# Pieces for the last blocks of the first sparse sum, earlier clears, and rare rows handled block by block

## The chip, the cores and the metric

The kernel runs on one core of a Trainium2 chip. The metric is the device time of one execution in microseconds, from the host's single launch. Engines are TensorE (PE; PEld is its weight load), VectorE (DVE), ScalarE (ACT), GpSimd (POOL) and SyncE (SP). Each has its own instruction queue, and they meet only through semaphores. DMAs issued from SP, ACT and POOL share 16 DMA engines.

## The reference

A network of four graph layers and four expert layers over 3125 nodes with 256 features, all in f32. The change touches the preparation of the edges and the first graph layer:

```python
dst = jnp.minimum((3125 * jax.random.uniform(key, (50000,)) ** 2.0).astype(jnp.int32), 99999)
_o = jnp.argsort(dst, stable=True)
src, dst = src[_o], dst[_o]
edge_weight = jax.random.uniform(key, (50000,), jnp.float32, 0.0, 1)
...
def _spmm(edge_src, edge_dst, edge_val, dense):
    msgs = dense[edge_src] * edge_val[:, None]
    return jax.ops.segment_sum(msgs, edge_dst, num_segments=N_NODES)
# first graph layer, x normalized: relu(spmm(x @ W1) + b1), then elu(spmm(h @ W2) + b2)
```

The 50000 edges are sorted by destination, and small destinations are the most frequent: the share of edges below node d is sqrt(d / 3125). Later graph layers use only how often a pair of nodes is joined (the count), or the transposed graph.

## The kernel before

**Tables.** The sparse sums are made dense. A table in HBM, `table_pairs`, holds for each (source, destination) the sum of weights and the count of edges, 8 bytes. It is stored in seven blocks of destinations: six of 512 columns (`CUT`) and one of 128, of which 53 are used (`BLOCKS` = 7, `TILES` = 25 tiles of 128 sources, NP = 3200). `clear_pairs` (L226) zeroes it with 50 DMAs of 1600 KB from the tile `zero`, each waiting for the last, in the order of the blocks (8 per wide block); `clear_back` (L249) zeroes the transposed table with 25 more.

**Merging.** The edges lie in 49 lines (`LINES`) of 1024, in the sorted order. A first `nc.Block` makes constants (POOL, then DVE casts), loads the edges (`load_edges`, L202: DVE blanks `edge_i` and `edge_w`, then SP issues six DMAs) and x. A barrier of all engines ends it. In the second, `turn_edges` (L279) turns the edges to columns and computes on DVE `bound`: for each block of destinations, how many scatters must have landed before the block is complete, and how many clears the first lines need. DVE there also fills `pick`, a selector of 49 x 128 columns of which `merge_edges` (L384) makes rows on PE. `merge_edges` compares edges within and across units of 512 and adds up equal ones, in 98 units on PE, DVE and ACT. `spread_edges` (L547) on POOL scatters each line of sums into the table with 8 indirect DMAs with add: 27 lines (`BUILT`) in this stage, 22 in the next. Lines before the 18th (`EARLY`) need only the clears that `bound` names, the others all of them. At the block's end is a barrier again.

**First sum (l0a).** `dense_layer` (L704) computes sum = h^T x table. For each block of destinations it goes through 25 parts (`parts`), one per tile of sources: SP loads a part of the table (128 x 512 pairs, 512 KB) into a ring of 12 slots (`abuf`), PE makes two matmuls of it into `sum_psum` (each is two records in the trace, as f32 is), and DVE takes the largest count of the part (`peaks`). A slot is used again when `used` and `peaked` have passed. Ahead of a block SP waits until `bound[b]` scatters have landed; ahead of the sixth and the seventh, all 49 lines. After a block ACT copies the sum (`gathered`), and PE multiplies it by the weights (`project`) within the next block, after its fifth part (`AHEAD`). The gates of a recurrent unit (`gru`) are computed on PE, DVE and ACT ahead of blocks 3 and 4.

**Second sum (l0b).** The same table and the same loop, with 16 slots. DVE also adds up the counts (`count`), and ACT casts them to f16 (`cast`) and stores them (`store`) in `table_counts` for later layers. Where a row of sources has a count above 2048, f16 does not hold it: such rows ("rare") are ranked (`rare_rows_dve` L1012, `rare_rows_pe` L1046), gathered from the table for all seven blocks (`rare_rows_pool` L1069), narrowed (`rare_rows_act` L1058), and what the narrowing lost is kept in `peel.rest`. All of this stands ahead of the loops of PE, ACT and DVE. POOL then scatters 13 lines of the transposed table. The lines that decide what waits for what:

```python
if landed is not None and q == 0:                                   # SP, L747
    for half in range(2):
        sp.wait_ge(landed[half], needed[b] if b < BLOCKS - 1 else 16 * UNIT * LINES)
...
if peel is not None:                                                # ACT, L772
    rare_rows_act(nc, k, act, peel)
...
pe.wait_ge(k.bounds_ready, 1)                                       # PE, L419, ahead of all merging
```

## Time and profile before

| what | value |
|---|---|
| three runs | 3514.41, 3514.07, 3508.93 us; median 3514.07 |
| the profiled execution | 3507.7 us, span of the core 3505.6 us |
| busy share of PE, DVE, ACT, POOL | 77%, 41%, 27%, 49% |
| granted TensorE clock, mean | 0.89 of full |
| start up to the first merging matmul | 0 to 53.8 us |
| merging and 27 lines of scatters | 53.8 to 472.8 us |
| first sum, l0a | 472.8 to 880.9 us |
| second sum, l0b | 880.9 to about 1230 us |

Times in the rows are from the start of the span. A timeline row is: start, length, engine, line of the kernel, operation, what is written <- what is read, shape, number merged (a row of several runs from the first's start to the last's end), and in brackets the idle time of the engine just before, with what ended it. "SPq" rows are issues of DMAs, not their transfer.

### The profile page before, as it was taken

What the parts mean: (1) busy time and instruction counts of PE and PEld (TensorE: products, weight loads), DVE (VectorE), ACT (ScalarE), POOL (GpSimd) and SP (SyncE); (2) the same over time, 40 slices, a digit from 0 to 9 for tenths busy, and PEclk for the clock granted to TensorE, in tenths of its full rate; (3) what the DMA queues carried; (4) which work ended last, traced back from release to release, by engine and by line L of the source; (5) the groups of instructions that cost most, each with busy time, mean ns of one, the idle gap of its engine ahead of it and who ended that gap; (6) DMA issues with size and microseconds to landing.
All of it is one profiled execution on the core that took longest, in us unless ns stands there. A gap on an engine that the chain in (4) does not pass through costs nothing. (4 is left out here: it accounts for less than half of the span.)

```text
span 3505.6 us, 44946 instructions
## 1 busy us (share of the span) xinstructions
PE 2716.8 (77%) x14264; PEld 1648.5 (47%) x14265; DVE 1452.7 (41%) x4756; ACT 936.1 (27%) x2265; POOL 1726.7 (49%) x1269
## 2 busy tenths in 40 slices
PE   2344468988799957579989959699879799967991
PEld 1122223444344546544545545344479455557981
DVE  8899952443355462452330153431233300061226
ACT  3899920000243322330110011030134300012323
POOL 2888878881486016788188216488010300014545
PEclk9999999999899959889999955599889899968995
DMA  7999877765899626654154134454000444318994
GB/s 268 299 287 295 284 241 202 206 189 188 298 369 327 220 73 218 201 116 91 33 121 91 31 114 140 130 122 89 18 27 0 129 128 126 94 40 295 344 338 133
DMA packets 444104, 605.99 MB, mean 173 GB/s; under 512 B 167007, under 2 KB 346337, under 8 KB 433940
## 3 DMA queue, kind: packets, MB, share of 16 engines
q1 hardware_dynamic: 287828, 532.66, 43.6%
q0 software_dynamic: 130896, 50.61, 12.0%
q10 hardware_dynamic: 25200, 20.49, 1.7%
q8 instruction: 91, 1.49, 0.2%
q14 instruction: 89, 0.73, 0.1%
HBM read 423.29 MB, written 180.32 MB: 172 GB/s over the span
## 5 line engine op out<-in xcount | busy, mean ns | idle before, releaser
L565 POOL DMA_INDIRECT table_t<-sums,index_from x392 | 637.1, 1625 | 227.8 <-issue 118.6
L565 POOL DMA_INDIRECT table_pairs<-sums,index_to x392 | 608.2, 1552 | 190.7 <-issue 119.3
L882 PE MATMUL sum_psum<-abuf,y 128*128 128x512 f32 (+1 forms) x1400 | 566.3, 564 | 71.2 <-DMA abuf<-table_pairs 50.1
L1190 PE MATMUL sum_psum<-abuf,pieces 128*128 128x512 f16 (+1 forms) x3150 | 614.9, 353 | 5.3 <-DVE pieces L1235 5.3
L882 PEld LDWEIGHTS sum_psum<-abuf,y 128*128 128x128 f32 x1400 | 253.4, 193 | 373.1 <-issue 298.0
L1190 PEld LDWEIGHTS sum_psum<-abuf,pieces 128*128 128x128 bf16 x3150 | 277.7, 98 | 312.1 <-DVE pieces L1235 6.2
L1730 POOL DMA_INDIRECT m_x_xin<-tokens,gather_i x178 | 173.9, 977 | 278.4 <-POOLq L1492 225.1
L882 PE MATMUL sum_psum<-abuf,acc 128*128 128x512 f32 (+1 forms) x700 | 293.5, 583 | 4.8 <-DMA abuf<-table_pairs 4.8
L1736 POOL DMA_INDIRECT results<-m_x_yo,land_i x178 | 175.2, 984 | 206.3 <-DVE m_x_yo L1851 136.4
L1800 PE MATMUL m_x_hp<-m_x_xt,m_x_wa 128*128 128x128 f32 (+1 forms) x1720 | 256.4, 301 | 23.3 <-DMA m_x_wa<-in_L_ffn_w_dram 7.2
L1786 PE MATMUL m_x_yp<-m_x_wb,m_x_h 128*128 128x256 f32 (+2 forms) x860 | 252.8, 427 | 14.9 <-ACT m_x_h L1829 10.9
L1829 ACT ACTIVATE m_x_h<-m_x_hp,m_x_b1t 128x128 f32<-128x128 f32 (+1 forms) x430 | 130.5, 367 | 475.3 <-PE m_x_hp L1800 468.9
L445 PE MATMUL merge_psum<-part,acc 128*128 128x6 bf16 x980 | 71.1, 167 | 239.8 <-DVE pass_on L519 133.6
L1800 PEld LDWEIGHTS m_x_hp<-m_x_xt,m_x_wa 128*128 128x128 f32 (+1 forms) x1720 | 222.2, 199 | 45.8 <-issue 30.0
L445 PEld LDWEIGHTS merge_psum<-part,acc 128*128 128x128 bf16 x980 | 57.0, 105 | 323.0 <-issue 320.7
L882 PEld LDWEIGHTS sum_psum<-abuf,acc 128*128 128x128 f32 x700 | 131.2, 203 | 162.6 <-issue 157.0
L821 ACT ACTIVATE gathered<-sum_psum 128x512 f32<-128x512 f32 (+1 forms) x42 | 20.5, 540 | 693.8 <-PE sum_psum L882 693.7
L469 ACT ACTIVATE away<-row_psum,edge_key 128x512 f32<-128x512 f32 x291 | 180.2, 703 | 62.0 <-PE row_psum L431 61.5
L489 DVE SCALAR_TENSOR_TENSOR acc<-row_psum,edge_key,acc 128x128 bf16<-128x128 f32 (+3 forms) x392 | 192.2, 546 | 1.1 <-PE row_psum L425 1.1
L1786 PEld LDWEIGHTS m_x_yp<-m_x_wb,m_x_h 128*128 128x128 f32 (+1 forms) x860 | 162.2, 208 | 49.5 <-issue 35.9
L473 ACT ACTIVATE acc<-away 128x512 bf16<-128x512 f32 x291 | 181.8, 652 | 0.0
L1851 DVE TENSOR_TENSOR m_x_yo<-m_x_yp,acc 128x256 f32<-128x256 f32 x122 | 51.8, 425 | 294.7 <-PE m_x_yp L1786 294.7
(425 smaller groups left out, 3544.6 us busy)
## 6 DMA issues: line engine op xcount, KB each, us to landing
abuf<-table_pairs SPq DMA_DIRECT2D x300, 512.0 KB, 7.5
table_pairs<-zero SPq DMA_DIRECT2D x50, 1600.0 KB
abuf<-table_counts SPq DMA_DIRECT2D x90, 640.0 KB, 4.4
table_t<-zero SPq DMA_DIRECT2D x25, 1600.0 KB, 5.6
abuf<-table_t SPq DMA_DIRECT2D x150, 256.0 KB, 2.6
m_x_wa<-in_L_ffn_w_dram SPq DMA_DIRECT2D x65, 512.0 KB, 5.0
m_x_wb<-in_L_ffn_w_dram SPq DMA_DIRECT2D x65, 512.0 KB, 6.6
table_counts<-peeled ACTq DMA_DIRECT2D x150, 128.0 KB, 8.1
```

Of the source, the lines that this page charges most:

```text
L445: mm = nc.tensor.matmul(to, k.same[:, u % 2, at(j) + i * P:at(j) + (i + 1) * P], k.part[:, g, c.start + j, :], start=(j == i), stop=(u == ...
L469: nc.scalar.activation(k.away[:, j, :], next_rows(u + 1), ACT.Abs, bias=column(k.edge_key, u, j), scale=-1.0).then_inc(apart, 1)
L473: nc.scalar.activation(k.later[:, u % 3, j, :], k.away[:, j, :], ACT.Relu, bias=1.0, scale=-1.0, accum_out=column(k.more, u, j)).then_inc( ...
L489: nc.vector.scalar_tensor_tensor(k.same[:, u % 2, at(j):at(j + 1)], own_rows(u)[:, 0:(j + 1) * P], column(k.edge_key, u, j), k.mask[:, (BL ...
L565: nc.gpsimd.indirect_dma_start(table[:, :], bass.IndirectOffsetOnAxis(ap=index[:, g, j:j + 1], axis=0), k.sums[:, g, j, 0:width], None, co ...
L882: mm = nc.tensor.matmul(k.sum_psum[:, b % 2, f, 0:n], h[:, c, f * P:(f + 1) * P], operand(i % ring, c - q * QUART, n), start=(c == 0), sto ...
L1190: mm = nc.tensor.matmul(k.sum_psum[:, b % 2, f, 0:n], pieces[:, v, c, f * P:(f + 1) * P], k.abuf[:, i % RING_HALF, c - g * AHEAD, 0:n], st ...
L1730: nc.gpsimd.indirect_dma_start(xin[:, c % ROUND, :], None, tokens, bass.IndirectOffsetOnAxis(ap=k.gather_i[:, c:c + 1], axis=0))\
L1736: nc.gpsimd.indirect_dma_start(results, bass.IndirectOffsetOnAxis(ap=k.land_i[:, d:d + 1], axis=0), yo[:, d % ROUND, :], None).then_inc(la ...
L1786: mm = nc.tensor.matmul(y_psum[:, u % 2, 0:D], h[:, u % 2, f, :], w, start=(f == 0), stop=(f == FB - 1))
L1800: mm = nc.tensor.matmul(h_psum[:, u % 2, f * P:(f + 1) * P], wa[:, u % W, b, f * FP:(f + 1) * FP], xt[:, u % 2, b * P:(b + 1) * P], start= ...
L1829: ins = nc.scalar.activation(h[:, u % 2, f, :], h_psum[:, u % 2, f * P:(f + 1) * P], func, bias=b1t[:, bass.ds(e * FB + f, 1)])
```

## The change

1. *Start.* `blanks` puts the blanks of the edges on POOL, ahead of the constants, and the zero tile first on DVE. `picks` moves the filling of `pick` from DVE to ACT. The two blocks become one, so the barrier between them goes; PE waits for `picked` ahead of the merging.
2. *Clears.* The 8 clears of block 0 come before the load of x, and two may be in flight, over two semaphores. The other 42 stay one at a time.
3. *Pieces.* In l0a block 4 is taken in two pieces of 256 columns and block 5 in four of 128, each with a bound of its own (11 bounds in all); the sixth block no longer waits for all lines at its first column. A piece has its 25 parts.
4. *Rare rows.* In l0b PE ranks ahead of part 3 and names ahead of part 5. ACT and DVE handle one block's rare rows within that block, after its 15th part; POOL gathers block 0 and 1 first, then one block every third line.

```diff
+PIECES = {BLOCKS - 3: ((0, 2 * P), (2 * P, 2 * P)), BLOCKS - 2: tuple((j * P, P) for j in range(SPAN))}
+STARTS = [(b, lo) for b in range(BLOCKS) for lo, _ in PIECES.get(b, ((0, CUT),))]
+LIMITS = len(STARTS)
...
+def blanks(nc, k, block):
...
+    @block.gpsimd
+    def _(pool):
+        nc.gpsimd.memset(k.edge_i[:], NP - 1).then_inc(k.edge_blank, 1)
+        nc.gpsimd.memset(k.edge_w[:], 0.0).then_inc(k.edge_blank, 1)
+
+    @block.vector
+    def _(dve):
+        nc.vector.memset(k.zero[:], 0.0).then_inc(k.zero_blank, 1)
...
+def picks(nc, k, block):
...
+        nc.gpsimd.memset(k.pick[:], 0.0).then_inc(k.picked, 1)
...
+        act.wait_ge(k.picked, 1)
+        act.wait_ge(k.const_cut, 3)
+        for at, scale in ((0, 1.0), (HIGH, 4096.0)):
+            own = slice(at, at + LINES)
+            nc.scalar.activation(k.pick[own, :, :], k.ident[own, own].unsqueeze(2).to_broadcast([LINES, LINES, P]),
+                                 ACT.Copy, scale=scale).then_inc(k.picked, 1)
...
+                if b and done:
+                    sp.wait_ge(k.cleared[1 - done % 2], 16 * ((done + 1) // 2))
+                if done >= 2:
+                    sp.wait_ge(k.cleared[done % 2], 16 * (done // 2))
+                sp.dma_start(table[at:at + n, :].rearrange("(p n) a -> p (n a)", p=P), k.zero[:])\
+                    .then_inc(k.cleared[done % 2], 16)
...
-        link(nc.vector.tensor_scalar(k.limit[:], k.count[0:1, 0:BLOCKS], float(CUT), float(CUT), ALU.mult, ALU.add))
+        for j, (b, lo) in enumerate(STARTS):
+            width = dict(PIECES.get(b, ((0, CUT),)))[lo]
+            nc.vector.memset(k.limit[:, j:j + 1], float(b * CUT + lo + width)).then_inc(link_sem, 1)
...
+        pe.wait_ge(k.picked, 3)
         pe.wait_ge(k.bounds_ready, 1)
...
+        if beside is not None:
+            beside(pool, 0)
+            beside(pool, 1)
         for g in range(first, first + lines):
...
+            if beside is not None and g > first and (g - first) % 3 == 0:
+                beside(pool, 1 + (g - first) // 3)
...
-    parts = [(b, q) for b in blocks for q in range(TILES // QUART)]
-    per_block = TILES // QUART
+    parts = [(b, q, lo, n) for b in blocks for lo, n in (cuts or {}).get(b, ((0, columns(b)),))
+             for q in range(TILES // QUART)]
...
+        return whole[:, :, 2 * lo:2 * (lo + width)]
...
-                if b == 0:
-                    needed = [sp.value_load(k.bound[0:1, j:j + 1], min_val=16 * UNIT, max_val=16 * UNIT * LINES)
-                              for j in range(BLOCKS - 1)]
+                if b < BLOCKS - 1:
+                    j = STARTS.index((b, lo))
+                    needed = sp.value_load(k.bound[0:1, j:j + 1], min_val=16 * UNIT, max_val=16 * UNIT * LINES)
...
-        if peel is not None:
-            rare_rows_act(nc, k, act, peel)
...
             if q == TILES - 1:
-                act.wait_ge(peel.rare_ready, BLOCKS)
+                act.wait_ge(peel.rare_ready, b + 1)
...
-                for q in range(AHEAD, TILES):
+                for q in range(AHEAD, 3 * AHEAD):
                     cast(b, q)
+                rare_narrow_act(nc, k, act, peel, b)
+                for q in range(3 * AHEAD, TILES):
+                    cast(b, q)
...
-        if peel is not None:
-            rare_rows_pe(nc, k, pe, peel)
...
+            if peel is not None:
+                rare_rows_pe(nc, k, pe, peel, i)
...
-                    mm = nc.tensor.matmul(k.sum_psum[:, b % 2, f, 0:n], h[:, c, f * P:(f + 1) * P],
+                    mm = nc.tensor.matmul(k.sum_psum[:, b % 2, f, lo:lo + n], h[:, c, f * P:(f + 1) * P],
...
+                blanks(nc, k, block)
                 constants(nc, k, block)
                 load_edges(nc, k, block, a)
+                picks(nc, k, block)
+                clear_pairs(nc, k, block, pairs, 0, 1)
                 load_x(nc, k, block, a["x"])
-            with nc.Block() as block:
-                clear_pairs(nc, k, block, pairs)
+                clear_pairs(nc, k, block, pairs, 1, BLOCKS)
```

Three places of the order, first DVE at the start, before: the blanks of `edge_i` and `edge_w`, the barrier, and the filling of `pick` up to the first copies of turned edges.

```order
L210 MEMSET edge_i 128x1024
L211 MEMSET edge_w 128x1024
L212 MEMSET zero 128x3200
...
L291 MEMSET pick 128x3136
L294 CAST edge_f<-edge_i 128x1024 [waits edges_in_78]
L297 TENSOR_REDUCE ends<-edge_f 128x1 [waits edge_given_83]
L298 TENSOR_REDUCE ends<-edge_f 128x1
L299 TENSOR_SCALAR edge_h<-edge_f 128x1024
L300 TENSOR_SCALAR pick<-ident 49x6272 [waits edge_link_85]
L303 TENSOR_SCALAR pick<-ident 49x6272
L308 TENSOR_SCALAR spare<-lane 128x1 x8
```

And now, DVE from its first instruction; `count` and `ident_b` are the first and the last of the constants' casts.

```order
L113 MEMSET zero 128x3200
...
L163 CAST count<-count_i 128x128 [waits const_row_79]
...
L172 CAST ident_b<-ident 128x128 [waits const_cut_78]
...
L325 CAST edge_f<-edge_i 128x1024 [waits edges_in_80]
L328 TENSOR_REDUCE ends<-edge_f 128x1 [waits edge_given_86]
L329 TENSOR_REDUCE ends<-edge_f 128x1
L330 TENSOR_SCALAR edge_h<-edge_f 128x1024
L332 TENSOR_SCALAR spare<-lane 128x1 [waits edge_link_88]
L332 TENSOR_SCALAR spare<-lane 128x1 x7
L339 COPY edge_src<-row_psum 128x392 [waits edge_turned_87]
```

The two blanks, the barrier and the three writes of `pick` have left DVE.

SP in l0a, from block 4 to the end of block 6, before (128x1024 is one part of 512 pairs):

```order
L762 DMA abuf<-table_pairs 128x1024 [waits l0a_used_131,l0a_peaked_140,pairs_laid1_102,pairs_laid0_101]
L762 DMA abuf<-table_pairs 128x1024 [waits l0a_peaked_140,l0a_used_131] x24
L762 DMA abuf<-table_pairs 128x1024 [waits l0a_used_131,l0a_peaked_140,pairs_laid1_102,pairs_laid0_101]
L762 DMA abuf<-table_pairs 128x1024 [waits l0a_peaked_140,l0a_used_131] x24
L762 DMA abuf<-table_pairs 128x256 [waits l0a_used_131,l0a_peaked_140,pairs_laid1_102,pairs_laid0_101]
L762 DMA abuf<-table_pairs 128x256 [waits l0a_peaked_140,l0a_used_131] x24
```

And now, SP for block 4 and the first two pieces of block 5; the last two and block 6 follow in the same form. TENSOR_LOAD is the load of a bound into a register.

```order
L790 TENSOR_LOAD bound
L790 ISA x2
L801 DMA abuf<-table_pairs 128x512 [waits l0a_used_134,l0a_peaked_143,pairs_laid1_105,pairs_laid0_104]
L801 DMA abuf<-table_pairs 128x512 [waits l0a_peaked_143,l0a_used_134] x24
L790 TENSOR_LOAD bound
L790 ISA x2
L801 DMA abuf<-table_pairs 128x512 [waits l0a_used_134,l0a_peaked_143,pairs_laid1_105,pairs_laid0_104]
L801 DMA abuf<-table_pairs 128x512 [waits l0a_peaked_143,l0a_used_134] x24
L790 TENSOR_LOAD bound
L790 ISA x2
L801 DMA abuf<-table_pairs 128x256 [waits l0a_used_134,l0a_peaked_143,pairs_laid1_105,pairs_laid0_104]
L801 DMA abuf<-table_pairs 128x256 [waits l0a_peaked_143,l0a_used_134] x24
```

Each piece is 25 loads of its width, with a bound and a wait on the landed lines (`pairs_laid`) ahead of its first.

PE at the seam of l0a and l0b, before:

```order
L848 MATMUL out_psum<-weight,gathered 53x256 x2
L2450 UNCONDITIONAL_BRANCH
L831 UNCONDITIONAL_BRANCH
L1050 MATMUL rare_psum<-ln_work,before 128x25
L1051 MATMUL rare_psum<-ln_work,ones 128x25
L1054 MATMUL rare_psum<-where,sel 128x2 x25
L882 MATMUL sum_psum<-abuf,acc 128x512 x60
L848 MATMUL out_psum<-weight,gathered 128x256 x8
L858 MATMUL tally_psum<-ones,tally 128x1 x4
```

And now:

```order
L2500 UNCONDITIONAL_BRANCH
L870 UNCONDITIONAL_BRANCH
L920 MATMUL sum_psum<-abuf,acc 128x512 x6
L1093 MATMUL rare_psum<-ln_work,before 128x25
L1094 MATMUL rare_psum<-ln_work,ones 128x25
L920 MATMUL sum_psum<-abuf,acc 128x512 x4
L1099 MATMUL rare_psum<-where,sel 128x2 x25
L920 MATMUL sum_psum<-abuf,acc 128x512 x50
L884 MATMUL out_psum<-weight,gathered 128x256 x8
L894 MATMUL tally_psum<-ones,tally 128x1 x4
L920 MATMUL sum_psum<-abuf,acc 128x512 x50
```

Six matmuls of the sum (three parts) now stand ahead of the ranking, and four more (two parts) ahead of the naming, the 25 matmuls of `sel`.

## Rows read from the trace of the kernel before

**Rows 1.** Timeline of all engines, the start, to the first merging matmul.

```profile
5.43 0.91 DVE L210 MEMSET edge_i<- 128x1024 int32 x1 [0.49 <-DVE ident_b L138]
...
7.45 0.40 SPq L220 DMA_DIRECT2D edge_i<-in_src_dram  x1
...
16.29 48.77 SPq L243 DMA_DIRECT2D table_pairs<-zero  x9
17.01 2.67 DVE L291 MEMSET pick<- 128x3136 uint32 x1 [6.25 <-PEq L2381]
19.60 0.63 DVE L294 CAST edge_f<-edge_i 128x1024 f32<-128x1024 int32 x1
...
23.24 6.68 DVE L300 TENSOR_SCALAR pick<-ident 49x6272 f16<-49x6272 f32 x1
...
51.06 0.50 DVE L356 TENSOR_TENSOR inside<-limit,lowest 1x343 f32<-1x343 f32 x1
...
53.57 0.14 DVE L367 TENSOR_SCALAR bound<-bound_f 1x1 int32<-1x1 f32 x1
...
53.77 1.03 PE L425 MATMUL row_psum<-edge_h,pick 113*128 113x512 f16 x2 [29.55 <-DVE bound L367]
```

**Rows 2.** Timelines of GpSimd and VectorE, first scatter and end of the merging.

```profile
65.70 1.77 POOL L565 DMA_INDIRECT table_pairs<-sums,index_to  x1 [61.21 <-DVE index_from L533]
...
471.33 0.16 DVE L533 TENSOR_TENSOR index_from<-spot_from,score 128x8 int32<-128x8 f32 x1
...
472.80 1.54 POOL L565 DMA_INDIRECT table_pairs<-sums,index_to  x1 [7.15 <-POOLq L2385]
```

**Rows 3.** Timelines of PE and GpSimd in the first sum.

```profile
739.77 1.03 PE L1379 MATMUL gru_bank<-gru_wht,gru_ht 128*128 128x256 f32 x4
748.21 12.13 PE L882 MATMUL sum_psum<-abuf,y 128*128 128x512 f32 x20 [7.41 <-DMA abuf<-table_pairs]
...
811.23 11.39 PE L882 MATMUL sum_psum<-abuf,y 128*128 128x512 f32 x20 [11.43 <-DMA abuf<-table_pairs]
...
825.91 38.33 PE L882 MATMUL sum_psum<-abuf,y 128*128 128x512 f32 x100
...
877.04 1.85 PE L848 MATMUL out_psum<-weight,gathered 128*53 128x256 f32 x4 [0.41 <-ACT gathered L821]
...
801.91 1.55 POOL L565 DMA_INDIRECT table_pairs<-sums,index_to  x1 [0.30 <-issue]
```

**Rows 4.** Timelines of all engines and of PE, first 90 us of the second sum.

```profile
881.90 77.21 SPq L762 DMA_DIRECT2D abuf<-table_pairs  x40
886.18 0.47 DVE L1021 TENSOR_REDUCE ln_work<-peaks 128x25 f32<-128x175 f32 x1 [6.44 <-DMA rows<-in_L_gnn_b_dram]
...
889.41 3.49 DVE L1031 TENSOR_TENSOR sel<-ln_work,count 128x3200 bf16<-128x3200 f32 x1
...
893.64 30.94 PE L882 MATMUL sum_psum<-abuf,acc 128*128 128x512 f32 x64
...
923.49 1.22 ACT L790 ACTIVATE peeled<-abuf 128x512 f16<-128x512 f32 x2
...
968.37 45.25 PE L882 MATMUL sum_psum<-abuf,acc 128*128 128x512 f32 x100
```

**Rows 5.** Rates of narrow work: PE timeline, PE groups by form, SP timelines.

```profile
3190.07 1.95 PE L1800 MATMUL m_x_hp<-m_x_xt,m_x_wa 128*128 128x128 f32 x16
3191.85 1.89 PE L1786 MATMUL m_x_yp<-m_x_wb,m_x_h 128*128 128x256 f32 x8
3193.58 0.38 PE L1776 MATMUL m_x_tp<-ident,m_x_xin 128*128 128x128 f32 x2
...
L1800 PE MATMUL m_x_hp<-m_x_xt,m_x_wa 128*128 128x128 f32 x1496 | 194.0, 281 | 16.8 <-DMA m_x_wa<-in_L_ffn_w_dram 7.2 <-DMA m_x_wb<-in_L_ffn_w_dram 6.4 <-issue 2.8
...
862.10 10.55 SPq L762 DMA_DIRECT2D abuf<-table_pairs  x14
...
868.69 3.43 SPq L762 DMA_DIRECT2D abuf<-table_pairs  x7
```

More of the change, by code:

```diff
@@ L544, in merge_edges, with spread_edges @@
     k.taken = taken
-def spread_edges(nc, k, block, laid, table, index, width, first, lines, begin=0, ready=None, last=False):
+def spread_edges(nc, k, block, laid, table, index, width, first, lines, begin=0, ready=None, last=False,
+                 beside=None):
     each = UNIT * 16
@@ L567, in _ @@
                         k.sums[:, g, j, 0:width], None, compute_op=ALU.add).then_inc(laid[half], 16)
+        if beside is not None:
+            for b in range(2 + (lines - 1) // 3, BLOCKS):
+                beside(pool, b)
         if last:
@@ L716, in dense_layer @@
     blocks = range(BLOCKS)
-    parts = [(b, q) for b in blocks for q in range(TILES // QUART)]
-    per_block = TILES // QUART
+    parts = [(b, q, lo, n) for b in blocks for lo, n in (cuts or {}).get(b, ((0, columns(b)),))
+             for q in range(TILES // QUART)]
+    upto = [sum(1 for part in parts if part[0] <= b) for b in blocks]
     prepared = s["normed"]
@@ L885, in _ @@
             mm.then_inc(s["used"], 1)
[L886 removed]
+            if (q + 1) * QUART == AHEAD and lo == 0:
                 if b:
@@ L965, in _ @@
                     count(b, c)
-            if peaks is not None and b < len(blocks):
-                for c in range(AHEAD):
-                    peak(b, c)
+            mine = [i for i, part in enumerate(parts) if part[0] == b] if peaks is not None else []
+            for i in mine[0:AHEAD]:
+                peak(i)
             if b:
@@ L2409, in some @@
             done[0] += groups
-            return lambda block: spread_edges(nc, k, block, [k.sem(f"back{first}_{half}") for half in range(2)], back, k.index_from, 1, first, groups,
-                                              first, None, True)
+            return lambda block, beside=None: spread_edges(
+                nc, k, block, [k.sem(f"back{first}_{half}") for half in range(2)], back, k.index_from, 1, first, groups,
+                first, None, True, beside)
         def layer(name, table, finish, h, weight=None, weight_in=None, meanwhile=lambda block: None, rows_in=(),
```

188 lines of the change are left out of this document (92 added, 96 removed).

## The prediction

> **What bounds the kernel now.** The page lists busy shares of a program with many stages, and no engine is busy throughout, so I left it early. The diff touches only the first quarter of the span: the start, the first sum (layer l0a) and the start of the second (l0b). For these I read the timelines of all engines, and asked in each stretch what lets the next stage begin.
>
> The start [rows 1]. The merging of edges begins with the first PE matmul at 53.77 us, and that waits for VectorE's last bound (53.57). VectorE's chain can be followed backwards: edge_f at 19.60, and in the middle two selections into pick of 6.68 us each. The edges were asked for only at 7.45, after VectorE had blanked their tiles, and the clearing of the table began at 16.29, in a block of its own behind an all-engine barrier.
>
> The end of the first stage [rows 2]. GpSimd's 27 lines of scatters run from 65.70 with a start every 1.85 us, and end at 465.65. VectorE finishes merging at 471.49, and GpSimd goes on at 472.80. So merging, not scattering, ends the stage, and 7.15 us of GpSimd are idle there.
>
> The first sum [rows 3]. From 472.80 to 803.46 GpSimd lays 22 lines, 15.0 us each with small stalls. PE must wait for a bound of landed lines before each block of 512 columns. The destinations are sorted, and the share of edges below node d is sqrt(d/3125) by the reference, which gives bounds of 20, 28, 35, 40, 45 and 49 lines for blocks 0 to 5. PE stands idle 7.41 us ahead of block 4 and 11.43 ahead of block 5, and begins both slowly: the first 20 records of block 5 took 11.39 us, where 100 such records in l0b took 45.25 [rows 4], so 9.05 for 20. It is PE that comes last in l0a, behind GpSimd's last line.
>
> The second sum [rows 4]. Its loads are issued from 881.90. PE's first sum matmul is at 893.64, behind the ranking of the large counts. ScalarE's first cast is at 923.49, behind all seven gathers of the rare rows. The ring of 16 cannot turn over without the casts, and PE reaches the second block's steady run only at 968.37.
>
> **The change, part by part.** *Start.* The two blank memsets of the edges go to GpSimd, ahead of its constants, so the six edge loads can be issued at about 2.8 instead of 7.45. GpSimd's constants move back by two memsets of the size of the 0.91 us ones, 1.9 us in all, and VectorE's casts end near 7. The edges should have landed by about 8: 2.1 us of issue and 3 of landing. The barrier and the pick memset (2.67) are gone from VectorE's way. Its chain from edge_f to the last bound took 34.1 us (19.60 to 53.71). Out go 13.4 for the two selections, in come about 1.7: ten more tiny memsets and three operations of 539 elements instead of 343, which cost 0.50 [rows 1]. This gives 22.4, so the merging starts at 30 to 31 instead of 53.77: **23 us sooner**. If the edges land 5 us later than I think it is 18.
>
> What must keep up: ScalarE now fills pick, two passes of 6272 elements. No such pass is in the trace; VectorE's took 6.68. At that length, started near 9 behind the memset and the load of the table, they end at 22 to 24, under the 30. Were each 4 us longer, PE would begin to wait for them; at 8 us longer, the lower end of this term, it is 15. The first 8 clears must have landed for GpSimd's first scatter, now wanted at 42. Nine were issued in 48.77 us beside the load of x [rows 1], so about 6 each; from 5 on even that ends at 53. With two in flight and x behind them I expect 4 to 5 each, 37 to 45. A delay up to 2.9 us is free: 27 lines then end at 445.1 + 2.9, while the merging ends at 448.0. x is wanted at merging unit 12, at 80, and lands long before. The next thing late in this stage is GpSimd itself.
>
> *First sum.* PE finishes the second gru at 740.80 [rows 3]; less 23 that is 717.8. Block 4's first half needs line 42, landed at about 699 − 23 = 676, so its loads are in the ring when PE comes: the 7.41 of idle and the slow start are gone. What a narrow matmul costs is the question. The rows of the last FFN [rows 5] show weights of the same 128x128 and the same f32: 16 records of 128 columns between starts 3190.07 and 3191.85, so 0.111 each, and 8 of 256 columns in 1.73, so 0.216 [rows 5]; wide ones are 0.452 (45.25 over 100) [rows 4]. So halves and quarters cost PE about what the whole does: block 4 takes 200 x 0.216 + 3.5 for the projection = 46.7, to 764.5. Block 5 is 400 x 0.111 + 3.5 = 47.9 by PE. By SP's issue it is slower: seven parts of 128 KB took 3.43 us, 0.52 from start to start [rows 5], of which about 12 are issued ahead: 46 us and 3 of landing, and a load of a bound ahead of each piece, to which I give 2 in all. Block 5 ends near 814. Its bounds are lines 46, 47, 48 and 49, landed by 781: PE reaches the last piece at 802, so no piece waits. From block 5's end to the end of the layer it took 16.9 us (862.0 to 878.9); it stays so. l0a ends at 831 instead of 878.9, of which 23 are the shift and **25 are new; I take 23**, for the turns of ring, VectorE and SP that the sum holds to be perfect. Bounds: 27 if SP keeps PE's pace, and about 0 if the parts come at 0.75 us, the pace of 14 narrow parts of block 6 (10.55 us), whose ring was held by VectorE [rows 5].
>
> *Trainium skill.* Four narrow records cost as much as a wide one, 0.444 against 0.452 [rows 4, 5]. "TensorE: Matmul & The Clock Gate", section Back-to-back issue gap, gives about 81 ns at 128 columns and 131 at 512, so a narrow one costs 62% of a wide one; block 5's PE work would become 45.3 x 2.47 = 112 us and the time about 3518, an estimate. These f32 rows speak against it.
>
> *Second sum.* PE may begin when the first part has landed: the row loads ahead of it had by 886.18, so 887. It does three parts, the two rank matmuls, two parts, the naming, and goes on. VectorE needs the ranks for its chain to sel (3.49), so part 5 may wait about 2 us. Thirty parts at 1.81 are 54.3; 1.4 for the rare matmuls, 2 for sel, 2.4 for a slow start (11.39 against 9.05) and 4.3 for project and tally give 951.4 against 968.37: **16 us** saved. ScalarE's casts (0.61 each) [rows 4] have no rare rows ahead of them until part 15, and the stall in the ring goes. What is queued behind the moved waits: 10 casts behind the one narrowing per block, whose gather was issued more than 10 us earlier; GpSimd's scatters behind a gather every third line. Seven gathers of about 1 us move among 13 lines that end far before the layer: free. If the 16 loads of 512 KB set the pace, or PE waits for sel for 6 us, it is 9; with no slow start 19.
>
> **Sum.** −23 − 23 − 16 = −62. Behind l0b nothing is changed, and PE was the last to finish in both sums, so all of it should arrive. The profiled execution took 3507.7 (span 3505.6), the three runs 3508.93 to 3514.41; I set the sum against their median 3514.07: **3452 us**, of which a profile would show 3446.
>
> **Rivals.**
> (a) *The pieces are held by their loads.* 100 small loads with strided rows of 1 KB beside the scatters; the pace of 0.75 us per part [rows 5] gives 75 us for block 5 instead of 51, and the layer gains nothing but the shift: 3475. For it: SP's 0.52 is already over PE's 0.444. Against: in the narrow block SP was waiting for VectorE, not for data.
> (b) *The start gives less.* Clears at 6 us each end at 53, and the scatters begin 11 us later than the sum has them: 2.9 are free, so the term is 15 and the time 3460. For it: no row shows clears two deep. Against: x shared the engines with the first of those nine.
> (c) *Slower: narrow matmuls cost their own length.* Records of 128 columns have a mean length of 281 ns [rows 5]. If they followed each other at that length, since each waits for its own weights, block 5 would be 400 x 0.281 = 112 us instead of 44, and block 4 at no less 56 instead of 43: 81 us more, against 62 gained, 3533. It turns to a loss from 0.25 us per record of both blocks: 600 x 0.25 is 62 over the 88 of the sum. Against it stand 16 starts in 1.78 us. The skill's rule above is this mechanism, milder.
> (d) *The change does not reach the end*: a later stage gives the time back, for instance by a lower granted clock or GpSimd's scatters for the later table. Nothing behind l0b waits for anything that l0a sets; 3510.
>
> **How the numbers follow.** Forecast 0.60 (3438 to 3464); (a) 0.15; (b) 0.16; (c) 0.04; (d) and other nulls 0.05. The range holds the forecast, (b) and (a): 3438, which is the sum with all upper ends (24, 27, 19) and 6 of drift in the median, to 3482. A measurement can hardly tell less than 0.2% (7 us). Faster 0.92, same 0.03, slower 0.05.
>
> **What would show it.** First merging matmul at 30 to 31; first scatter at 42 to 46; l0a's scatters resuming near 450. In PE's rows of l0a no idle time ahead of blocks 4 and 5, granted clock 1.00, and 100 narrow records in 11 to 13 us. PE's first matmul of l0b within 6 us of SP's first load there, and the ScalarE casts right behind. I would be wrong if the narrow records stood apart waiting for loads, if the merging waited for pick, or if the first scatter waited for the clears beyond 45.

## The result and the profile after

| | before | after |
|---|---|---|
| median of four runs, us | 3513.82 | 3464.17 (3463.91 to 3470.91) |
| span of the profiled execution, us | 3505.6 | 3462.2 |
| first merging matmul, us of the span | 53.77 | 33.24 |
| scatters go on behind the merging (for l0a) | 472.80 | 452.80 |
| last projection of l0a | 877.04 | 848.39 |
| second block of l0b in its steady run | 968.37 | 923.40 |
| loads of the later dense sum with two weights | 2756.01 | 2712.43 |

The ratio is 0.9864 (95%: 0.9852 to 0.9876), 50 us less by the medians, 43 by the two profiled executions. The forecast of 3452 is 12 us below the measured time, which lies in the range of 3438 to 3482, at the upper edge of the part (3438 to 3464) that belongs to the forecast alone. By the stages the gain is 20.0 (start), 8.7 (l0a) and 16.3 (l0b), 45.0 in all. The sum had 23, 23 and 16.

**Start.** Timelines of SyncE, GpSimd, VectorE, ScalarE and TensorE of the kernel after (start, duration, line, operation, count, idle before it and what ended it), against [rows 1]:

```profile
2.66 0.40 SPq L248 DMA_DIRECT2D edge_i<-in_src_dram  x1
...
4.84 25.61 SPq L275 DMA_DIRECT2D table_pairs<-zero  x8
...
14.98 15.46 SPq L275 DMA_DIRECT2D table_pairs<-zero  x5
...
5.71 5.33 POOL L120 MEMSET pick<- 128x6272 f16 x1 [0.23 <-POOL acc L155]
...
5.48 0.21 DVE L164 CAST count_b<-count_i 128x128 bf16<-128x128 int32 x1
...
5.68 5.39 DVE L166 CAST order<-order_i 128x50 bf16<-128x50 int32 x1
5.78 5.34 DVE L167 CAST blank<-blank_i 128x66 f32<-128x66 int32 x1
5.88 5.26 DVE L168 CAST where<-count_i 128x25 bf16<-128x25 int32 x1
...
11.74 0.69 DVE L325 CAST edge_f<-edge_i 128x1024 f32<-128x1024 int32 x1 [0.25 <-DVE ident_b L172]
...
11.07 10.88 ACT L128 ACTIVATE pick<-ident 49x6272 f16<-49x6272 f32 x2 [4.22 <-POOL pick L120]
...
33.24 1.01 PE L453 MATMUL row_psum<-edge_h,pick 113*128 113x512 f16 x2 [16.90 <-DVE bound L394]
...
45.16 1.77 POOL L599 DMA_INDIRECT table_pairs<-sums,index_to  x1 [33.43 <-DVE index_from L561]
```

The edges are asked for at 2.66 as forecast. The last five of the eight clears (the second row, of a window of its own) start every 3.8 us. The first scatter goes out at 45.16, inside the 42 to 46 of the forecast, and what it waits for is VectorE's index, not a clear. ScalarE's two passes of 5.4 us end far ahead of the first merging matmul. But three casts of at most 66 elements each take 5.3 us and end, all of them, with GpSimd's memset of pick at 11.04. The cast of the edges, which has nothing to do with pick, stands in line behind them.

**l0a.** Timeline of TensorE from the end of the second gru, against [rows 3]:

```profile
721.32 1.03 PE L1423 MATMUL gru_bank<-gru_wht,gru_ht 128*128 128x256 f32 x4
722.18 4.69 PE L920 MATMUL sum_psum<-abuf,y 128*128 128x256 f32 x20
726.72 1.89 PE L884 MATMUL out_psum<-weight,gathered 128*128 128x256 f32 x8
733.32 3.47 PE L884 MATMUL out_psum<-weight,gathered 128*128 128x256 f32 x8 [4.71 <-DVE acc L947]
736.62 43.23 PE L920 MATMUL sum_psum<-abuf,y 128*128 128x256 f32 x200
779.69 3.61 PE L884 MATMUL out_psum<-weight,gathered 128*128 128x256 f32 x16
783.14 19.16 PE L920 MATMUL sum_psum<-abuf,y 128*128 128x128 f32 x152
802.87 8.69 PE L920 MATMUL sum_psum<-abuf,y 128*128 128x128 f32 x68 [0.56 <-DMA abuf<-table_pairs]
...
820.93 14.66 PE L920 MATMUL sum_psum<-abuf,y 128*128 128x128 f32 x116 [0.98 <-DMA abuf<-table_pairs]
...
848.39 1.07 PE L884 MATMUL out_psum<-weight,gathered 128*53 128x256 f32 x4 [0.41 <-ACT gathered L860]
```

A group can end with parts of the next block: the 200 records at 736.62 are 180 of block 4 and 20 of block 5, whose narrower shape the row doesn't show. Both long waits of before are gone. Two costs are new: 4.71 us of idle in the middle of the projection of block 3, with a second half that takes 3.47 us instead of 1.89, and block 5, whose narrow records follow at 0.126 us in their first stretch (152 records in 19.16 us) where [rows 5] had 0.111. Block 5 ends at 833.2, since the last 20 of the 116 records are block 6's.

What TensorE waits for at 728.6 shows in the windows (busy us and, in brackets, instructions of PE, PEld, DVE, ACT, POOL; then granted clock, DMA share, GB/s):

```profile
722.00:730.00 8.00, 6.61 (x30) 5.25 (x28) 5.36 (x11) 1.78 (x3) 6.78 (x5) 1.00 0.23 1
730.00:733.00 3.00, 0.00 (x0) 0.00 (x0) 2.93 (x8) 0.00 (x0) 2.69 (x2) 0.99 0.21 14
733.00:736.00 3.00, 2.68 (x6) 2.19 (x7) 1.56 (x6) 0.00 (x0) 2.40 (x2) 0.50 1.03 257
```

VectorE is at work on the tail of the gru and on five peaks up to 733, while TensorE is through its five narrow parts of block 4 in 4.5 us; five wide ones took 12.13 before [rows 3] and covered that tail. The granted clock is 0.50 behind the idle time, the level of 1.2 GHz.

**l0b.** Timeline of TensorE, against [rows 4]:

```profile
859.05 7.34 PE L920 MATMUL sum_psum<-abuf,acc 128*128 128x512 f32 x12 [9.60 <-DMA abuf<-table_pairs]
...
871.75 0.78 PE L1099 MATMUL rare_psum<-where,sel 128*128 128x2 bf16 x25 [1.30 <-DVE sel L1070]
872.39 46.85 PE L920 MATMUL sum_psum<-abuf,acc 128*128 128x512 f32 x100
...
923.40 45.24 PE L920 MATMUL sum_psum<-abuf,acc 128*128 128x512 f32 x100
```

It begins 6.6 us behind its first load, waits 1.30 us for sel, and has no stall in the ring.

### The profile page after: what moved, and what is told of

The parts are those of the page before. It is cut to its first block and busy times, and to the rows that moved or that the text cites. A ratio compares the mean times of both kernels' runs of the same rounds, so it can differ in the third digit from the quotient of the medians.

```text
span 3462.2 us, 46104 instructions
## 1 busy us (share of the span) xinstructions
PE 2713.9 (78%) x14664; PEld 1693.4 (49%) x14665; DVE 1455.3 (42%) x4861; ACT 947.4 (27%) x2267; POOL 1731.7 (50%) x1272
## 3 DMA queue, kind: packets, MB, share of 16 engines
q1 hardware_dynamic: 302228, 532.67, 44.8%
## 5 line engine op out<-in xcount | busy, mean ns | idle before, releaser
L920 PE MATMUL sum_psum<-abuf,y 128*128 128x512 f32 (+3 forms) x1800 | 567.1, 474 | 55.6 <-DMA abuf<-table_pairs 34.4
L920 PEld LDWEIGHTS sum_psum<-abuf,y 128*128 128x128 f32 x1800 | 299.1, 191 | 313.6 <-issue 245.0
L1844 PEld LDWEIGHTS m_x_hp<-m_x_xt,m_x_wa 128*128 128x128 f32 (+1 forms) x1720 | 222.4, 200 | 46.7 <-issue 28.9
L993 DVE TENSOR_REDUCE peaks<-abuf 128x1 f32<-128x128 f32 (+2 forms) x275 | 118.6, 453 | 140.4 <-DMA abuf<-table_pairs 135.9
```

What stands on the lines that cost most here:

```text
L920: mm = nc.tensor.matmul(k.sum_psum[:, b % 2, f, lo:lo + n], h[:, c, f * P:(f + 1) * P], operand(i % ring, c - q * QUART, n), start=(c == 0 ...
L1844: mm = nc.tensor.matmul(h_psum[:, u % 2, f * P:(f + 1) * P], wa[:, u % W, b, f * FP:(f + 1) * FP], xt[:, u % 2, b * P:(b + 1) * P], start= ...
```

## The experiments

Times are medians; each was compared with the kernel before on the same chip. Two things blur them: the point at which the scatters go on lies between 451.6 and 456.7 us in kernels with the same start, and the part of the span behind the second steady run of l0b, which no kernel changes, took 2537.2 to 2545.9 us. So I read the stages in the traces. "l0a" is from the scatters going on to the last projection, "l0b" from there to the second steady run.

| kernel | time | ratio to before (95%) | l0a | l0b |
|---|---|---|---|---|
| before | 3513.8 | | 404.2 | 91.3 |
| after | 3464.2 | 0.9864 (0.9852 to 0.9876) | 395.6 | 75.0 |
| undo_pieces | 3474.2 | 0.9881 (0.9864 to 0.9897) | 403.6 | 74.9 |
| undo_start | 3488.0 | 0.9929 (0.9912 to 0.9946) | 392.6 | 74.0 |
| undo_rare | 3487.6 | 0.9929 (0.9913 to 0.9946) | 395.3 | 92.5 |
| pieces_alone | 3505.8 | 0.9972 (0.9963 to 0.9982) | 393.9 | 93.5 |
| block4_alone | 3474.2 | 0.9889 (0.9873 to 0.9906) | 404.1 | 75.2 |
| block5_alone | 3472.2 | 0.9882 (0.9860 to 0.9904) | 397.4 | 75.3 |
| both_halves | 3459.2 | 0.9849 (0.9833 to 0.9865) | 389.5 | 74.0 |
| two_queues | 3473.7 | 0.9883 (0.9866 to 0.9900) | 404.5 | 74.8 |
| two_queues_free | 3473.9 | 0.9887 (0.9866 to 0.9907) | 397.2 | 74.2 |
| ring8 | 3470.3 | 0.9876 (0.9858 to 0.9894) | 399.4 | 75.9 |
| halves_quartered | 3451.4 | 0.9824 (0.9806 to 0.9843) | 389.1 | 73.9 |
| halves_late_pick | 3450.9 | 0.9823 (0.9809 to 0.9836) | 382.9 | 75.4 |

### What each part is worth

**undo_pieces**

```diff
-PIECES = {BLOCKS - 3: ((0, 2 * P), (2 * P, 2 * P)), BLOCKS - 2: tuple((j * P, P) for j in range(SPAN))}
+PIECES = {}
```

> The changed kernel with its pieces undone (blocks 4 and 5 of l0a whole again, seven bounds); the start and the handling of the rows of large counts stay as changed. Theory A, read from the trace after: the pieces are worth what l0a's end moved beyond the start, 9.4 us, so l0a ends near 859 us of the span and the kernel takes 3472 to 3476 us. Theory B, the prediction's own sum: the pieces are worth 23 us and something else in l0a gave 14 back; then this kernel takes about 3487 us. Theory C: once the start is 20 us earlier the scatters are done soon enough for whole blocks, and the pieces are worth nothing or cost: 3464 us or less.

3474.2, and l0a 8.0 us longer than after: theory A. The waits for the scatters are back, in the timeline of TensorE:

```profile
728.62 11.72 PE L920 MATMUL sum_psum<-abuf,y 128*128 128x512 f32 x20 [5.81 <-DMA abuf<-table_pairs]
...
791.61 10.98 PE L920 MATMUL sum_psum<-abuf,y 128*128 128x512 f32 x20 [11.82 <-DMA abuf<-table_pairs]
```

**undo_start**

```diff
-                clear_pairs(nc, k, block, pairs, 0, 1)
                 load_x(nc, k, block, a["x"])
-                clear_pairs(nc, k, block, pairs, 1, BLOCKS)
+            with nc.Block() as block:
+                clear_pairs(nc, k, block, pairs)
```

and the memsets and the selections into pick back on VectorE, the clears one deep.

> The changed kernel with its start undone (blanks, zero and pick cleared on VectorE, clears one deep behind the edges, two blocks of the program as before); pieces and rows of large counts as changed. If the three terms add up as the traces say (20, 9.4 and 15.6 us), it takes 3464 + 20 = 3484 us and l0a ends near 869 us. If the pieces are worth more when the scatters come later, since they start on columns whose lines have landed, it takes less: 3475 us at the prediction's full 23 us for the pieces.

By the trace the second steady run is 18.8 us later than after (22.8 at the scatters, of which l0a gives 3.0 back and l0b 1.0). The median says 24; the surplus lies in the blurred part.

**undo_rare**

```diff
-                rare_rows_pe(nc, k, pe, peel, i)
+                rare_rows_pe(nc, k, pe, peel)      # once, ahead of all parts
-                rare_narrow_act(nc, k, act, peel, b)
+                rare_rows_act(nc, k, act, peel)    # all blocks, ahead of the first cast
```

> The changed kernel with the rows of large counts handled ahead of l0b's first block again, all seven blocks at once; start and pieces as changed. Prediction and trace agree on 16 us: 3480 us (3478 to 3482), l0a's end where the changed kernel has it (849.5 us), and TensorE's steady run of l0b about 60 us later than without it. If l0b had gained from something else (an earlier free queue), less than 10 us comes back: under 3474 us.

l0b is 17.5 us longer, and its rows are those of before: 64 records, then 4.70 us of idle in the ring. In ScalarE's timeline the first cast is again at 893.91, behind the seventh narrowing of a gathered row (893.58); after has it at 859.03.

**pieces_alone** is both of these together: the kernel before with the pieces only.

> The kernel before with the pieces of blocks 4 and 5 alone. Theory A, additive: 3514 - 9.4 = 3504 us, l0a ends near 869 us of 878.9. Theory B, the prediction's sum, whose working stood on the times of before: 23 us, 3491 us, l0a's end near 856. What it differs by from theory A is what the earlier start took from the pieces: with scatters ending at 783 us in the changed kernel instead of about 803, a whole block 5 would wait less for them.

3505.8, near theory A's 3504. l0a gets 10.3 us shorter, not 8.0, so the earlier start took 2 us from the pieces: the fault was not in pricing them on the times of before. The parts add up: by the second steady run, undoing the start costs 18.8 us, the pieces 8.5 and the rare rows 17.4, which is 44.7, against 45.0 for all three.

### Why the pieces give 8 and not 23

**block4_alone** and **block5_alone**

```diff
+PIECES = {BLOCKS - 3: ((0, 2 * P), (2 * P, 2 * P))}            # block4_alone
+PIECES = {BLOCKS - 2: tuple((j * P, P) for j in range(SPAN))}  # block5_alone
```

> The changed kernel with pieces in block 4 only; block 5 whole. Theory A, by the starts of the blocks: with whole blocks TensorE's block 5 could not start before 791.6 us of the span (the last scatter is issued at 782 to 784 us and the first load lands after it), whatever block 4 did, so two halves in block 4 alone only lengthen the wait before block 5, and the time is that of the kernel with no pieces, 3474 us. Theory B, that each block's pieces bring their own part of the 9 to 10 us: about 3469 us.

> The changed kernel with pieces in block 5 only; block 4 whole. Theory A: block 4 whole ends at 779.8 us of the span as in the kernel with no pieces, 2 us behind the changed kernel (777.5), and block 5 in quarters follows at once, so 3466 us: block 5's quarters are worth 8 of the 10 us and block 4's halves 2. Theory B, each its own part: 3469 us. If block 5's slow pace comes from what block 4's halves leave behind, it is faster than the changed kernel: under 3462 us.

Halves in block 4 alone bring nothing: l0a 404.1 against 403.6 with no pieces. TensorE is through block 4 sooner and waits longer for the last lines:

```profile
789.77 11.49 PE L920 MATMUL sum_psum<-abuf,y 128*128 128x512 f32 x20 [13.43 <-DMA abuf<-table_pairs]
```

Quarters in block 5 alone bring 6.2 of the 8.0. The median of 3472 was above the 3466 expected; in its trace the scatters went on 3.3 us later than in undo_pieces (456.65 against 453.40), and everything behind followed. The wait ahead of block 5 is the one that must go; block 4's halves only pay once it has.

**both_halves**

```diff
+PIECES = {b: ((0, 2 * P), (2 * P, 2 * P)) for b in (BLOCKS - 3, BLOCKS - 2)}
```

> The changed kernel with block 5 in two pieces of 256 columns, as block 4, in place of four of 128: 50 loads of 256 KB in place of 100 of 128 KB. If the number of loads sets the pace of block 5 (SyncE issues one in 0.54 us, TensorE needs 0.444 us for four records of 0.111), 50 loads take 27 us of issue, TensorE sets the pace with 4 records of 0.216 us a part, 43 us in place of 52, and the kernel takes 3455 us. If the bytes a second set it (240 to 297 GB/s in block 5 now), block 5 stays at 52 us and the time at 3464 us. If the second half has to wait for the last scatters, TensorE stands before it and some of the 9 us is lost: 3460 us.

```profile
736.10 46.64 PE L920 MATMUL sum_psum<-abuf,y 128*128 128x256 f32 x200
...
786.03 43.13 PE L920 MATMUL sum_psum<-abuf,y 128*128 128x256 f32 x200
```

No wait in block 5. The second row is 180 records of block 5 and 20 of block 6 (53 columns, 0.113 each), so a record of 256 columns takes 0.227 us, twice the 0.1135 of 128 columns and not the 0.216 of [rows 5]. l0a is 6.1 us shorter than after, and the time lies 5 us below it. The quarters were too fine. Four runs then asked what is slow about them.

**two_queues** and **two_queues_free**

```diff
+            if other(i):      # every second part of block 5 is issued by ScalarE
+                continue
             sp.dma_start(room(i % ring, n), part_at(b, q, lo, n)).then_inc(loaded[i % ring], 16)
...
+        if q == 1:            # two_queues_free; in two_queues ahead of every load
+            act.wait_ge(loaded[(i - 1) % ring], 16 * ((i - 1) // ring + 1))
```

> The changed kernel with every second load of block 5 issued by ScalarE in place of SyncE; sizes and their number unchanged. If the pace of SyncE's issue sets block 5 (0.54 us a load), two issuing engines halve it, TensorE sets the pace at 0.444 us a part, 44 to 46 us in place of 52, and the kernel takes 3457 us. If the transfers themselves set it (128 KB each, in rows of 1 KB, with 12 buffers in the ring), nothing changes: 3464 us, with TensorE still waiting for them. ScalarE's load waits for SyncE's one before it, which could cost a few us at a piece's start: up to 3467 us.

> As the run with two issuing engines, but ScalarE waits for SyncE's load to land only once at the start of each piece; there the wait at every load may have eaten the lead of the ring. If SyncE's issue of 0.54 us a load sets the pace of block 5, its 95 later parts take 42 to 44 us in place of 52.3, TensorE without waits. If the ring's turn sets it (a buffer is asked for, lands 2.3 to 4.5 us later, waits for its place in line, is read and given back: 12 buffers in 6.3 us are 0.52 us a part), a second issuing engine changes little: 50 to 53 us for block 5 and about the changed kernel's time.

The first lost 9 us in l0a to its own waits and told nothing. In the second the 380 records behind the projection take 51.6 us, against 50.1 in the change. (The 52.3 in the expectations counted 20 records of block 6.) By this sum a second issuing engine changes nothing, but its timeline of TensorE shows why the sum misleads:

```profile
791.41 17.68 PE L936 MATMUL sum_psum<-abuf,y 128*128 128x128 f32 x136 [1.95 <-DMA abuf<-table_pairs]
...
812.48 9.33 PE L936 MATMUL sum_psum<-abuf,y 128*128 128x128 f32 x80 [0.30 <-DMA abuf<-table_pairs]
...
824.52 13.32 PE L936 MATMUL sum_psum<-abuf,y 128*128 128x128 f32 x116 [1.64 <-DMA abuf<-table_pairs]
```

And a window within the first of these rows:

```profile
796.00:805.00 9.00, 9.00 (x81) 9.00 (x81) 4.76 (x19) 0.00 (x0) 0.00 (x0) 1.00 0.88 278
```

Within a piece TensorE runs for 9 to 13 us without a wait, at 0.1135 us a record or 0.454 a part, and the loads of 128 KB come at 278 GB/s. All of the loss lies at the seams. About 2 us are a wait behind the projection, and behind it the granted clock is 0.50 from 792.2 to 795.6, another 1.6. Nearly 5 us fall between 805.7 and 824.5, around the starts of the last two pieces: there ScalarE's first load of the piece waits until SyncE's has landed, goes out 3.7 and 4.7 us behind it, and holds up all of ScalarE's later ones. That is the price of the experiment, not of the loads.

So look at SyncE's issues in the change (count, then shortest, median and longest in ns; 83 of them start between 784.24 and 829.01):

```profile
L801 SPq DMA_DIRECT2D abuf<-table_pairs x28: 323/382/383, 786.6 to 800.0; - x28
```

```profile
L801 SPq DMA_DIRECT2D abuf<-table_pairs x83: 319/382/1899, 784.2 to 829.0; - x83
```

Back to back they start 0.474 us apart (74 of the 82 steps lie between 0.41 and 0.50), where TensorE needs 0.454. Three steps, at the starts of the pieces, are 1.11 us, since the load of a bound stands there: 1.9 us more. Three issues are long, 1.90, 1.43 and 1.66 us: 3.8 us more. 82 x 0.474 + 1.9 + 3.8 is 44.6 of the 44.8 us.

It is not the ring that spaces them: at every issue from part 29 of block 5 on, the part twelve before, whose buffer it takes, had landed 2.5 us or more earlier. Nor do landings fall behind, the median is 3.0 us from issue to landing.

SyncE's issue is thus what holds the quarters. The Trainium skill, "DMA: Bandwidth & Descriptors", section Issuing engines are not separate DMA queues, has a second issuing engine save only the sequencer's time, since all transfers run on the same 16 engines; here that time is the limit, and with two engines the issues within a piece follow TensorE's 0.454.

What lengthens three of the issues is not shown; close to each of them the trace has a transfer of the instruction queue (783.2, 800.5, 817.9).

**ring8**

```diff
-RING_BESIDE = 12
+RING_BESIDE = 8
```

> The changed kernel with 8 buffers in l0a's ring in place of 12. If the ring's turn sets the pace of the quarters, a turn of 6.3 us over 8 buffers gives 0.6 to 0.8 us a part, and block 5 takes 60 to 79 us in place of 52.3; the wide blocks, at 1.81 us a part, have a turn of 14.5 us left and stay as they are. If SyncE's issue of 0.54 us or the bytes a second set it, block 5 stays at 52 us.

The same 380 records took 53.9 us, not 60 to 79, and 2.7 us of waiting stand together at one place, ahead of parts 13 and 14, with 3.4 us at a granted clock of 0.50 behind them. The ring's turn is not the limit.

**halves_quartered**

```diff
+                step = P if cuts and b == BLOCKS - 2 else n
+                for at in range(0, n, step):        # two steps of 128 columns per loaded part
                     for f in range(KD):
-                        mm = nc.tensor.matmul(k.sum_psum[:, b % 2, f, lo:lo + n], h[:, c, f * P:(f + 1) * P],
+                        mm = nc.tensor.matmul(k.sum_psum[:, b % 2, f, lo + at:lo + at + step], h[:, c, f * P:(f + 1) * P],
...
```

> The kernel with block 5 in two halves, but TensorE multiplies each loaded half part in two steps of 128 columns: the narrow records of the changed kernel (400 in block 5, weights loaded for each) on the loads of the halves (50 of 256 KB). Neither a second issuing engine nor a smaller ring moved the pace of the quarters, so what is left is the load of 128 KB itself or TensorE's own pace on narrow records behind a wait for each part. If it is the loads, block 5 takes 200 pairs of records less than before in waits: 44 to 46 us for its 400 records (0.111 to 0.115 each), and 3459 to 3462 us. If it is TensorE's own pace, they stay at 0.126 to 0.131: 50 to 52 us and 3465 to 3468 us.

```profile
785.35 43.13 PE L922 MATMUL sum_psum<-abuf,y 128*128 128x128 f32 x380
```

360 records of 128 columns and 20 of block 6 in 43.13 us, 0.1135 each, no wait. So TensorE can do the quarters at nearly the price of [rows 5], and what made them 0.126 in the change, 0.132 with the waits, is that they are loaded in 128 KB pieces, twice as many issues as the halves need. l0a agrees with both_halves (389.1 against 389.5) and so does the second steady run (915.19 against 915.94). The median of 3451.4 is below the 3459 to 3462 expected and below both_halves' 3459.2; since the stages are the same, that is the blurred part. The windows of block 5: whole (the kernel without pieces), in halves, and in quarters (after).

```profile
806.00:821.00 15.00, 15.00 (x35) 6.27 (x34) 11.27 (x19) 0.00 (x0) 0.00 (x0) 1.00 0.97 365
```

```profile
801.00:816.00 15.00, 15.00 (x68) 12.45 (x67) 6.81 (x17) 0.00 (x0) 0.00 (x0) 1.00 0.89 292
```

```profile
800.00:815.00 15.00, 14.06 (x113) 13.02 (x112) 7.80 (x28) 0.00 (x0) 0.00 (x0) 1.00 0.76 244
```

In the last column 365, 292 and 244 GB/s for rows of 4, 2 and 1 KB. This is no price list of load sizes. TensorE takes 290 GB/s in each form (512 KB in 1.81 us, 256 in 0.907, 128 in 0.454): the halves are brought as fast as they are used, the whole parts faster, while the ring fills. The quarters stay below it with a share of the DMA engines (the column before) of 0.76, and came at 278 with two issuing engines. TensorE, the ring's depth and the DMA engines are ruled out.

One trap in reading this: in the groups of TensorE from 786 to 829 in the kernel after, the narrow matmuls show 2.4 us of idle time and their weight loads twice that.

```profile
L920 PE MATMUL sum_psum<-abuf,y 128*128 128x128 f32 x326 | 41.1, 280 | 2.4 <-DMA abuf<-table_pairs 2.0
```

```profile
L920 PEld LDWEIGHTS sum_psum<-abuf,y 128*128 128x128 f32 x325 | 38.3, 188 | 4.9 <-DMA abuf<-table_pairs 4.2
```

A record lasts 0.28 us and the next follows after 0.11, so a wait shorter than the overlap of 0.17 leaves no gap. The pace (records per us) tells it, not the idle column.

### The repairs together

**halves_late_pick**

```diff
+LATE = {BLOCKS - 3: 10}
...
-            if (q + 1) * QUART == AHEAD and lo == 0:
+            if (q + 1) * QUART == (LATE.get(b, AHEAD) if cuts else AHEAD) and lo == 0:
...
         nc.vector.memset(k.zero[:], 0.0).then_inc(k.zero_blank, 1)
+        nc.vector.memset(k.pick[:], 0.0).then_inc(k.picked, 1)      # was on gpsimd
```

and the halves of both_halves.

> The changed kernel with three repairs: block 5 in two halves; the clearing of pick on VectorE, right behind zero, in place of GpSimd; the projection of block 3 behind 10 parts of block 4 in place of 5. Theory: (1) VectorE's casts no longer lie under GpSimd's 5.33 us memset, the edges are cast 3.3 us sooner and the first merging matmul comes at 29.9 us instead of 33.2, if the casts' 5.3 us each were the memset's doing; if they have another cause, it comes no sooner or, for the 2.67 us now on VectorE, later (36). (2) TensorE's wait of 4.7 us for VectorE in the middle of the projection shrinks to about 1 and the half clock behind it goes, 5 us in all; if VectorE's peaks, which give back the ring, are what it waits for anyway, the same idle turns up ahead of a later part. Against the 3459 us of the two halves alone: 3451 us; with neither repair working 3459 to 3462.

Timelines of VectorE and TensorE:

```profile
4.86 2.67 DVE L115 MEMSET pick<- 128x3136 uint32 x1 [0.60 <-issue]
...
7.72 0.18 DVE L164 CAST order<-order_i 128x50 bf16<-128x50 int32 x1
...
7.92 0.18 DVE L166 CAST where<-count_i 128x25 bf16<-128x25 int32 x1
...
29.83 1.01 PE L451 MATMUL row_psum<-edge_h,pick 113*128 113x512 f16 x2 [16.46 <-DVE bound L392]
```

```profile
718.30 9.23 PE L918 MATMUL sum_psum<-abuf,y 128*128 128x256 f32 x40
727.37 1.89 PE L882 MATMUL out_psum<-weight,gathered 128*128 128x256 f32 x8
729.52 1.99 PE L882 MATMUL out_psum<-weight,gathered 128*128 128x256 f32 x8 [0.26 <-DVE acc L945]
```

Both repairs do what was expected: the same casts take 0.18 us, merging begins at 29.83, the idle time in the projection is 0.26 instead of 4.71, its second half takes 1.99. Its second steady run comes at 906.98, 16.4 us before the kernel after has it. The time is 3450.9 us, 0.9823 of before (0.9809 to 0.9836), against 0.9864 (0.9852 to 0.9876) for the change: 13 us less, and the intervals do not touch. It beats both kernels. halves_quartered reached the same time without two of the repairs, so by the times alone they can't be told from the blurred part; by the second steady run (915.19 there) they are worth 8 us.

## Why the prediction was right or wrong

**The bound.** Right. TensorE was last in both sums, and l0a and l0b gave their gain to the end: 45.0 us at the second steady run, 43.6 at the last dense sum. Rival (d) is out.

**Start, 23 forecast, 20 measured.** The steps held, with the first merging matmul 2.2 to 3.2 us late and the scatters 3. The step that failed is "VectorE's casts end near 7". The prediction priced GpSimd's memset of pick only by who waits for its result, ScalarE. It took 5.33 us and held three casts of VectorE for that time; moved to VectorE, it cost 2.67 and the casts 0.18, and merging began 3.4 us sooner, all of the miss. The memset itself was also longer than the prediction let it be (ScalarE "started near 9", it was 11.07): 6272 elements of f16 on GpSimd against 3136 words of 32 bits on VectorE [rows 1], 0.85 us for 1000 elements in both. Rival (b), clears of 6 us, is out: two deep they came every 3.8 us, and the first scatter did not wait for them.

The Trainium skill has a mechanism for it: "SBUF — State Buffer", section Who interferes with whom, says that casts on VectorE can run in a mode that takes a port pair shared with GpSimd, and that whoever has it first blocks the other for the whole instruction. The three casts agree, 5.3 us beside a memset of 5.33 us; the runs show the holding, not the port. It would have been the page to read against this change.

**First sum, 23 forecast, 8 to 9 measured.** "The 7.41 of idle and the slow start are gone" and "no piece waits" were right. Two steps were not.
- Block 4 was given 46.7 us by TensorE alone; it took 55.3 (722.18 to 777.5). The projection of block 3 stood behind five parts, and the cut made these five shorter than VectorE's gru tail. That is 4.7 us of idle and 1.6 at the lower clock; the repair gets 6.6 us of l0a back. The remaining 2 are 200 records of 0.227 us, where 0.216 was forecast. The scatters are not the reason, since both_halves has 0.227 in block 5, behind the last of them; why the last FFN has 0.216 stays open. The prediction asked what the whole block costs, not what its first five parts had covered.
- Block 5 was given 49.5 us (764.5 to 814), though its own terms, 46, 3 and 2, add up to 51; it took 55.7 (777.5 to 833.2). The pace was right, and so was its reason, SyncE's issue: 0.52 from seven parts [rows 5], against 0.474 back to back and, with the long issues, 0.52 without the bounds. The three bounds cost the 2 us that were given. What failed is that SyncE goes on issuing from its lead of about 12: the lead was there, but no load was issued from 779.93 to 784.24, 3.8 us lost, and the next landing took 4.5 us, not 3. VectorE gives the ring back with its peaks, and they stand behind its takes from the projection: in its timeline twelve parts are peaked in a row from 783.88, and the next part lands only at 788.8, when TensorE has used the lead up.

```profile
783.68 0.28 DVE L965 TENSOR_SCALAR acc<-acc 128x256 f32<-128x256 f32 x1
783.88 2.41 DVE L993 TENSOR_REDUCE peaks<-abuf 128x1 f32<-128x128 f32 x12
788.80 0.29 DVE L993 TENSOR_REDUCE peaks<-abuf 128x1 f32<-128x128 f32 x1 [2.52 <-DMA abuf<-table_pairs]
```

  And the better cut was one factor away: with halves the same working gives TensorE 0.864 us a part (0.907 measured), far above SyncE's issue, and no half had to wait for its load in the runs.

Rival (a), pieces held by their loads, was thus the right mechanism but of smaller size: 0.53 us a part, not 0.75, and by the issue, not by the strided rows. l0a's 8.7 us lie nearer to its 0 than to the 23 of the sum.

**What narrow matmuls cost.** Right: four narrow records for one wide one, 0.1135 us against 0.111 forecast, and two halves of 0.227 as well. Rival (c) is out. The Trainium skill, "TensorE: Matmul & The Clock Gate", section Back-to-back issue gap, has 81 ns at 128 columns against 131 at 512, by which block 5 would have cost 2.5 times a whole one, an estimate; four records of 0.1135 against one of 0.452 say 1.00, and the measurement decides.

**Second sum, 16 forecast, 16.3 measured** (17.5 by undo_rare). The start was 6.6 us behind the first load, not 5, and the wait for sel 1.30, not 2; the rest as worked out. (From 968.37 to the 951.4 of the terms it is 17 us, of which the sum took 16.)

**The total.** By the stages the sum is 17 us too high (62 against 45.0), by the medians 12 (62 against 50). The 5 us between lie behind l0b, where runs scatter by up to 9 us, so that part is luck. That 3464.2 falls in the range is owed to its upper part, which was drawn for rivals (a) and (b), and not to the first sum's term.

## What to carry to other kernels

Where a block is cut so that it can start sooner, look at everything that stood behind its first parts: a projection, a tail of another engine, a ring's turn had been covered by their length. Cut no finer than the wait asks for; two pieces removed the same wait as four with half the loads to issue. Compare the time of one issue with the engine's time on what it brings: 0.474 against 0.454 us is already a loss. And when an experiment's sum doesn't move, look where within it the time went; here its own waits hid that it worked. And where a memset goes to GpSimd to free VectorE, check what VectorE does in those microseconds: here it was held as long as if it had done the work itself, twice as long in fact.

## What was not expected of the hardware

- A GpSimd memset of 5.33 us stretched three VectorE casts from 0.18 to 5.3 us.
- SyncE's issues of loads, each behind a wait, start 0.474 us apart at best; three of 83 took 1.4 to 1.9 us, which these runs do not explain.
- With one issuing engine loads of 128 KB in rows of 1 KB ran at 244 GB/s with the DMA engines' share at 0.76, with two at 278 within a piece. A ring of 8 in place of 12 did not change the pace of the issues, most of them 0.47 us apart.
- An f32 record of this sum takes 0.1135 us at 128 columns, 0.227 at 256 and 0.452 at 512.
- Clears of 1.6 MB two deep started every 3.8 us (five from 14.98 to 30.12); one deep, before, every 5.2 (27.76, 32.98, 38.20), and the first beside the load of x took over 11.
